# Scan stage: 32 channels of four states per tile, states summed by 32-column products, channel chunk as the outer loop

## What was changed

The 128 partitions of a unit now hold 32 channels of four states. The chunk of 128 channels is the outer loop; within it go four groups of four states, and in each group four units of 32 channels. `delta` and `du` are stored to DRAM by channel and loaded four times over, once for each quarter of the partitions, chunk by chunk into two slots. TensorE sums the four states of a unit by a 128x32 product into one of four column groups of `y_ps`, which shrinks to two banks; `decay` grows from two banks to four, and `hc` shrinks to one group. The direct term comes from a product with a diagonal of D, the B rows are loaded once for a segment, and the steps are moved.

```diff
+JS = 4
+NJ = P // JS
+GROUP_S = DS // JS
+CUNITS = GROUP_S * JS
+QUADN = CH * GROUP_S
 RING = 8
-DRING = 2
-BRING = 8
-QS = 4
+DRING = 4
...
+    "PE": [(3, "O", 0), (7, "O", 1), (11, "X", 0), (11, "direct", 0), (13, "X", 1), (15, "X", 2), (17, "X", 3), (21, "Z", 0),
+           (23, "Z", 1), (23, "P", 0), (25, "T", 0), (27, "T", 1), (27, "direct", 1), (29, "T", 2), (31, "T", 3),
+           (35, "Z", 2), (37, "Z", 3), (43, "direct", 2), (59, "direct", 3)],
+    "ACT": [(13, "X", 0), (15, "X", 1), (17, "X", 2), (19, "X", 3), (22, "silu", 0), (23, "Z", 0),
+            (25, "Z", 1), (26, "P", 0), (28, "T", 0), (30, "T", 1), (32, "T", 2), (34, "T", 3),
+            (36, "abs", 0), (36, "exp", 0), (37, "Z", 2), (38, "one", 0), (39, "Z", 3), (40, "ln", 0), (42, "silu", 1),
+            (46, "apply", 0)],
+    "DVE": [(2, "skip", 3), (5, "O", 0), (9, "O", 1), (14, "conv", 0), (16, "conv", 1), (18, "skip", 0), (18, "conv", 2),
+            (20, "conv", 3), (26, "P", 0), (29, "LN", 0), (33, "LN", 1), (34, "skip", 1), (42, "soft", 0), (43, "soft", 1),
+            (44, "soft", 2), (50, "skip", 2)],
+    "Pool": [(36, "root", 0), (50, "u", 0), (50, "u", 1), (50, "u", 2), (50, "u", 3)],
 }
-SSM_BEHIND = ("skip", "O", "LN", "root", "apply")
+SSM_BEHIND = ("O", "LN", "root", "apply")
 SSM_OWN = ("direct",)
...
-        delta = [s.sb(f"delta{v}", [P, CH, SEG]) for v in range(2)]
-        du = [s.sb(f"du{v}", [P, CH, SEG]) for v in range(2)]
+        delta = s.sb("delta", [P, CH, SEG])
+        du = s.sb("du", [P, CH, SEG])
+        delta_s = s.sb("delta_s", [P, 2, JS, SEG])
+        du_s = s.sb("du_s", [P, 2, JS, SEG])
...
-        hc = s.sb("hc", [P, RING, SEG])
-        b_sb = s.sb("b_sb", [P, BRING, SEG])
+        hc = s.sb("hc", [P, JS, SEG])
+        b_sb = s.sb("b_sb", [P, 2, GROUP_S, SEG])
...
-        y_ps = s.ps("y_ps", [P, CH, SEG])
...
+        y_ps = s.ps("y_ps", [P, 2, SEG])
...
+                def store_channels(rows, row, t, out, n):
+                    sp.dma_start(rows[bass.ds(row, DI)].rearrange("(c p) n -> p c n", p=P), t[:]).then_inc(out, 16)
+                    sp.wait_ge(out, n * 16 + 16)
+                def load_states(t, rows, row, slot, landed):
+                    for j in range(JS):
+                        sp.dma_start(t[j * NJ:(j + 1) * NJ, slot],
+                                     rows[bass.ds(row, P)].rearrange("(a p) n -> p a n", p=NJ)).then_inc(landed[slot], 16)
+                def chunk(row, slot):
+                    load_states(delta_s, delta_rows, row, slot, delta_in)
+                    load_states(du_s, du_rows, row, slot, du_in)
+                def prepare(n, v, b_row, row, freed):
+                    sp.wait_ge(soft_done, n * 3 + 3)
+                    store_channels(delta_rows, row, delta, delta_out, n)
+                    sp.sem_inc(delta_seen, 1)
+                    if freed is not None:
+                        sp.wait_ge(carry_done, freed)
+                    load_states(delta_s, delta_rows, row, 0, delta_in)
+                    sp.wait_ge(u_done, n * CH + CH)
+                    store_channels(du_rows, row, du, du_out, n)
+                    load_states(du_s, du_rows, row, 0, du_in)
...
+                    if not (isinstance(n, int) and n == 0):
+                        sp.wait_ge(carry_done, used[0])
+                    chunk(rows[1], 1)
+                    sp.wait_ge(carry_done, used[1])
+                    chunk(rows[2], 0)
+                    if more:
+                        store_b(n + 1, b_row)
+                        load_b(1 - v, b_row)
+                    sp.wait_ge(carry_done, used[2])
+                    chunk(rows[3], 1)
                     if xT_ahead:
                         sp.wait_ge(z_filled, n * CH + 2 * CH)
                         load_xT(n + 2)
-                    load_b(n, 3, rows[3], rows[2])
                     if more:
-                        store_b(n + 1, rows[4])
-                        load_b(n + 1, 0, rows[4], rows[3])
+                        prepare(n + 1, 1 - v, b_row, rows[4], used[3])
                     if behind:
                         store(n - 1)
+                        sp.wait_ge(stored, n * 16 + 16)
                         load_x2(n)
...
-                        st, c = k // CH, k % CH
-                        if c == 0 and st:
-                            pe.wait_ge(hc_done, n * DS + st)
-                            self.spread_c(n, v, st)
-                        if k >= CH:
-                            self.add(n, k - CH)
...
+                        q = k // JS
+                        if k % JS == 0 and q:
+                            pe.wait_ge(hc_done, n * QUADN + q)
+                            self.spread_c(v, q)
+                            self.add(n, q - 1)
...
-                    def add(self, n, k):
-                        st, c = k // CH, k % CH
-                        pe.wait_ge(hc_done, n * DS + st + 1)
-                        if st == 0 and not (isinstance(n, int) and n == 0):
-                            pe.wait_ge(skip_done, n * CH + c + 1 - CH)
-                        pe.matmul(y_ps[:, c], ident_f[:], hc[:, k % RING], start=(st == 0), stop=(st == DS - 1)
-                                  ).then_inc(add_done, 1)
...
+                    def add(self, n, q):
+                        c, g = q // GROUP_S, q % GROUP_S
+                        pe.wait_ge(hc_done, n * QUADN + q + 1)
+                        if g == 0 and not (isinstance(n, int) and n == 0 and c < 2):
+                            pe.wait_ge(skip_done, n * CH + c - 1)
+                        for j in range(JS):
+                            mm = pe.matmul(y_ps[j * NJ:(j + 1) * NJ, c % 2], adds[:], hc[:, j],
+                                           start=(g == 0), stop=(g == GROUP_S - 1))
+                        mm.then_inc(add_done, 1)
...
-                        pe.wait_ge(direct_done, n * CH + c + 1)
-                        pe.matmul(y_ps[:, c], ident_f[:], pre[:, c], start=False, stop=False).then_inc(direct_added, 1)
+                        pe.matmul(y_ps[:, c % 2], d_diag[:, c], xc[v][:, c], start=False, stop=False).then_inc(direct_added, 1)
...
-                        st, c = k // CH, k % CH
-                        if k == 0:
-                            act.wait_ge(soft_done, n * 3 + 3)
+                        c, j = k // CUNITS, k % JS
+                        if k % CUNITS == 0:
+                            act.wait_ge(delta_in[c % 2], n * 2 * JS * 16 + (c // 2 + 1) * JS * 16)
                         act.wait_ge(scan_done, n * UNITS + k + 1 + RING - DRING)
-                        act.activation(decay[:, k % DRING], delta[v][:, c], ACT.Exp, scale=a_neg[:, c, st:st + 1]
+                        act.activation(decay[:, k % DRING], delta_s[:, c % 2, j], ACT.Exp, scale=a_neg[:, k:k + 1]
                                        ).then_inc(decay_done, 1)
...
+                        r = q * JS % RING
+                        dve.wait_ge(scan_done, n * UNITS + q * JS + JS + RING)
+                        dve.wait_ge(c_filled, n * QUADN + q + 1)
+                        dve.wait_ge(add_done, n * QUADN + q + 1)
+                        dve.tensor_tensor(hc[:], h[:, r:r + JS], c_ps[:].unsqueeze(1).broadcast_to([P, JS, SEG]),
                                           ALU.mult).then_inc(hc_done, 1)
...
+                    def skip(self, c, n, v):
+                        dve.wait_ge(add_done, n * QUADN + (c + 1) * GROUP_S + 1)
+                        if c == 0 and not (isinstance(n, int) and n == 0):
+                            dve.wait_ge(o_filled, n * 2 + 1)
+                        dve.wait_ge(silu_done, n * 2 + 2)
+                        dve.tensor_tensor(yt[:, c], y_ps[:, c % 2], sz[v][:, c], ALU.mult).then_inc(skip_done, 1)
...
+                        c, g, j = k // CUNITS, k // JS % GROUP_S, k % JS
                         if k == 0:
-                            pool.wait_ge(u_done, n * CH + CH)
-                        if k % (QS * CH) == 0:
-                            pool.wait_ge(b_in[st // QS % 2], n * 32 + st // QS // 2 * 16 + 16)
+                            pool.wait_ge(b_in, n * JS * 16 + JS * 16)
+                        if k % CUNITS == 0:
+                            pool.wait_ge(du_in[c % 2], n * 2 * JS * 16 + (c // 2 + 1) * JS * 16)
                         pool.wait_ge(scan_done, n * UNITS + k + 1)
-                        pool.tensor_tensor(drive[:, k % RING], du[v][:, c], b_sb[:, st % BRING], ALU.mult
+                        pool.tensor_tensor(drive[:, k % RING], du_s[:, c % 2, j], b_sb[:, v, g], ALU.mult
                                            ).then_inc(drive_done, 1)
```

## What the kernel has to compute

```python
xz = x @ W_in
x_b, z = jnp.split(xz, 2, axis=-1)
xc = _silu(conv4(x_b))                       # causal, four taps
proj = xc @ W_xproj
delta = softplus(proj[..., :16] @ W_dt + b_dt)
B_in, C_in = proj[..., 16:32], proj[..., 32:]
A_bar = jnp.exp(delta[..., None] * -jnp.exp(A_log))
Bx = delta[..., None] * B_in[:, :, None, :] * xc[..., None]
def step(h, ins):
    a_t, bx_t, c_t, xc_t = ins
    h = a_t * h + bx_t
    return h, jnp.einsum('bds,bs->bd', h, c_t) + D_param * xc_t
y = scan(step) * _silu(z)
out = y @ W_out
```

## Where the time went without the edit

| | before |
|---|---|
| time, median of 3 runs | 3260.88 us (3256.96 to 3265.1) |
| the profiled execution: its own time / its span | 3259.73 / 3257.9 us |
| mean granted TensorE clock | 0.877 of full speed |
| busy in the span: TensorE, VectorE, ScalarE, GpSimd | 2473.0, 2212.6, 1484.6, 902.9 us |
| first scan begins / last scan begins | 1819.8 / 2968.9 us |

### Its profile

The page is one execution under the profiler, slowest core; times in us unless marked ns, Lnnn a source line. Parts: engine busy times, 40 slices in busy tenths (PEclk is TensorE's granted clock), DMA queues, the critical chain, the costliest instruction groups (busy, mean ns, idle before and its releaser), DMA issues. The chain is left out here.

```text
span 3257.9 us, 38270 instructions
## 1 busy us (share of the span) xinstructions
PE 2473.0 (76%) x11290; PEld 1166.2 (36%) x11291; DVE 2212.6 (68%) x2499; ACT 1484.6 (46%) x2579; POOL 902.9 (28%) x709
## 2 busy tenths in 40 slices
PE   7479998999999682699944477677767768674787
PEld 4123332333332162466631123233232323232455
DVE  1677776777773052122243799998999999996786
ACT  3026666666667510122212555554555454542443
POOL 3000000000000002100030556656565656572554
PEclk9569999999999886899976789897888888887899
DMA  5930321132000196101153000101011110111010
GB/s 182 161 147 8 41 38 23 23 38 32 14 12 15 44 263 207 55 29 32 32 168 122 18 33 33 52 33 39 33 39 43 42 46 26 39 52 47 20 39 33
DMA packets 133833, 191.74 MB, mean 59 GB/s; under 512 B 34202, under 2 KB 101274, under 8 KB 128554
## 3 DMA queue, kind: packets, MB, share of 16 engines
q1 hardware_dynamic: 124562, 160.99, 19.3%
q10 hardware_dynamic: 6032, 20.37, 1.6%
q0 software_dynamic: 3072, 8.39, 0.8%
HBM read 134.40 MB, written 55.31 MB: 58 GB/s over the span
## 5 line engine op out<-in xcount | busy, mean ns | idle before, releaser
L435 DVE TENSOR_REDUCE att_mx<-att_mx_ps 128x1 f32<-128x1024 f32 (+5 forms) x704 | 662.9, 978 | 238.7 <-PE att_mx_ps L315 157.4
L400 ACT ACTIVATE att_prob<-att_st_ps 128x512 f32<-128x512 f32 (+3 forms) x1280 | 602.8, 536 | 416.4 <-PE att_st_ps L315 254.9
L1608 POOL TENSOR_TENSOR ssm_drive<-ssm_du,ssm_b_sb 128x512 f32<-128x512 f32 x512 | 648.8, 1295 | 332.6 <-DVE ssm_h L1516 332.5
L1427 ACT ACTIVATE ssm_decay<-ssm_delta,ssm_a_neg 128x512 f32<-128x512 f32 x512 | 350.0, 690 | 506.1 <-DVE ssm_h L1516 505.0
L1516 DVE TENSOR_TENSOR_SCAN ssm_h<-ssm_decay,ssm_carry,ssm_drive 128x512 f32<-128x512 f32 x448 | 549.2, 1266 | 40.5 <-ACT ssm_decay L1427 36.3
L1347 PE MATMUL ssm_y_ps<-ssm_hc,all_ident_f 128*128 128x512 f32 x1024 | 549.5, 687 | 0.4 <-DVE ssm_hc L1526 0.4
L328 PE MATMUL att_mx_ps<-att_ka,att_qa 96*128 96x512 bf16 (+3 forms) x1280 | 383.8, 376 | 89.1 <-DVE att_mx L435 47.2
L346 PE MATMUL att_st_ps<-att_qa,att_ka 99*128 99x512 bf16 (+3 forms) x1280 | 391.7, 352 | 26.5 <-ACT att_prob L400 12.3
L771 POOL DMA_INDIRECT sorted_rows<-all_x,all_pos x32 | 31.0, 968 | 1206.8 <-issue 1206.8
L1347 PEld LDWEIGHTS ssm_y_ps<-ssm_hc,all_ident_f 128*128 128x128 f32 x1024 | 232.7, 228 | 261.6 <-issue 254.0
L359 PE MATMUL att_acc_ps<-att_prob,att_va 128*32 128x512 f32 (+3 forms) x2560 | 298.4, 540 | 0.0
(11 more groups left out here) (207 smaller groups left out, 2826.1 us busy)
## 6 DMA issues: line engine op xcount, KB each, us to landing
ssm_b_sb<-b_rows SPq DMA_DIRECT2D x32, 1024.0 KB, 4.8
att_qa<-qk_parts SPq DMA_DIRECT2D x48, 256.0 KB, 10.1
moe_w<-in_ew ACTq DMA_DIRECT2D x1, 8192.0 KB, 23.4
ctx_rows<-att_num SPq DMA_DIRECT2D x32, 256.0 KB, 2.0
wo_num<-ctx_rows SPq DMA_DIRECT2D x8, 1024.0 KB, 7.2
wo_inv<-inv_rows SPq DMA_DIRECT2D x32, 256.0 KB, 9.5
moe_w<-in_ew SPq DMA_DIRECT2D x1, 8192.0 KB, 40.6
sorted_rows<-all_zero ACTq DMA_DIRECT2D x5, 1024.0 KB, 28.1
```

The source lines that it names most:

```text
L400: act.activation(prob[:, e % PRING, c0:SEG], st_ps[:, e % 3, c0:SEG], ACT.Exp, scale=HD ** -0.5).then_inc(exp_done, 1)
L435: dve.tensor_reduce(mx[:, heads[0]:heads[-1] + 1, i, int(t0 > 0)], src, AX.X, ALU.max).then_inc(mx_read, 1)
L1427: act.activation(decay[:, k % DRING], delta[v][:, c], ACT.Exp, scale=a_neg[:, c, st:st + 1]).then_inc(decay_done, 1)
L1608: pool.tensor_tensor(drive[:, k % RING], du[v][:, c], b_sb[:, st % BRING], ALU.mult).then_inc(drive_done, 1)
```

## Forecast, written ahead of the run

VectorE was taken to set the pace in the scan stage, so only its waits could shrink. The terms -33 + 14 - 5 - 3 + 7 gave about -20 us: 3242 us, range 3218 to 3272.

## Timing with the edit

Change in run time: +0.38%.

The time went from 3260.7 us (3255.67 to 3265.28) to 3272.57 us (3261.98 to 3284.64), medians of 19 runs each: 1.0038 times the time before, with a 95% interval of 1.0028 to 1.0047. The kernel became slower by about 12 us.

The account below looks back on a forecast made before the run.

Parts of the forecast that it names:

- the round trip ahead of the first scan: Before the first scan: storing and loading delta and du through DRAM takes about 19 us, 5 overlapped, adding 14 us.
- The shorter X chain: Before the first scan: a shorter chain of X steps returns about 5 us.
- the first term: Scan stage: with four decay banks, about 33 us of VectorE's 43.3 us of waits for ScalarE's decay go.
- take no work from VectorE: Scan stage: VectorE keeps 512 scans and 128 products, other operations keep number and shape; time can come only from its waits.
- the new waits: Scan stage: new waits on the single hc buffer and f_ps add 7 us.
- TensorE's saved work: Scan stage: products summing y fall from 549.5 us to about 60, off the path; a lower clock costs a few us.
- The end: After the last product: one gating operation instead of four saves some 3 us.
- The named way to the other side: Seven segment boundaries: du's round trip comes late, 7 us each, 49 us, giving 3290 us; chance of slower 0.20.

## Afterwards

### Why the prediction was wrong

The forecast was 3242 us, faster; 3272.57 us came, slower. Its sum was: 33 us less waiting for the decay thanks to four banks, 14 more for the round trip of delta and du ahead of the first scan, 5 less for a shorter X chain, 3 less at the end, 7 more for new waits.

**The main cause of the measured outcome** is the round trip ahead of the first scan together with a gain in the segments that didn't come. With the first chunk loaded ahead from zeros, so that it makes no trip, the time was 3255.95 us, level with before (ratio 0.9994). The trip was priced at 14 us, by the 4.8 us of a like transfer, and added 15.1 to VectorE's wait there (21.59 us for 6.46). The shorter X chain was priced at 5: the start without that wait took 71.3 us before, 67.9 after, and 63.1 to 68.7 in all traces of the changed kernel and its variants. The sum of the two was forecast at 9 us and is 11.8 between the two executions compared. That step was about right.

**The step that failed is the first term**: that most of VectorE's waits for the decay would go because ScalarE may run four units ahead. They went from 43.3 to 46.3 us, and the scanning took 1148.3 us where it had taken 1149.1. The changed step table takes the lead away before it can help. At unit 39 ScalarE must copy the fourth Z product, which TensorE has behind a sum that needs VectorE to have weighed the group of units 32 to 35. ScalarE stands 5.89 us there in the third segment, has no lead left, and the Ln and the second Silu behind it, each between two table loads, stop VectorE again. Over the whole scanning ScalarE stood 49.1 us for Z products, where it had stood 10.1 before the change. I had asked how far ScalarE *may* run ahead, and not, step by step through the new table, what each step waits for.

The mechanism of the term holds, and its size was not set too high. With the copy and the second Silu placed later on ScalarE the time was 3233.46 us and the waits for the decay 9.7 us, 33.6 below those of the kernel before. With the same order and the banks put back to two it was 3278.65, so four banks are worth 45 us in that order. In the order of the change two banks took 3271.35 us, the same as four. The better of the two orders for each ring gives 3271.35 and 3233.46, a difference of 38 us. With the Silu alone placed later the time was 3268.16 us, so most of the gain needs the copy moved.

The table loads are part of the weight of those steps: the changed order has 42 of them within the scanning, at 1283 ns, where the old one had 28, as the two Silu activations no longer stand together. They don't decide by themselves: the kernel of 3233.46 us has the same 42. The Trainium skill ("ScalarE: Activation LUTs", *What ACT_TABLE_LOAD costs*) gives a load about 1283 ns, and the trace agrees. The Trainium skill adds there a drain that makes a switch about 2.66 us; here the load began as the activation before it ended (2217.55 and 2217.56 us) and the next activation 1.29 us after the load did (2217.56 to 2218.85 us), and the measurement decides.

**Two things the sum lacked.** The change was said to take no work from VectorE; the number and shape of its operations stayed, yet within the scanning it worked 1076.0 us instead of 1093.2, most of it in the 84 convolution operations, 76.6 us for 93.2. Why they became faster no run shows. Against that its idle time within the scanning grew by 16.4 us. Of these 3.0 are the decay; 7.4 are new waits ahead of splitting the B and C rows, 3.1 are ahead of the gating, and the rest is small. So the new waits were about 13 us, not 7, and with the convolution as slow as before the loss would, by this estimate, have been larger.

**That TensorE's saved work brings nothing was right**, though its own numbers were wrong. The forecast set 1024 recorded instructions against 512 products; the trace records 1024 in both kernels, two for each of the 512 products. They cost 215.9 us, not 60. The granted clock fell from 0.87 to 0.67 between 1835 and 2975 us, and the Z product in question took 3.78 us at a granted clock of 0.50, where one of the same shape took 1.98 us at 1.00 (from 1857.96 us). With idle products filled in, the clock was 0.82 over the same stretch and the time 3271.98 us, unchanged.

**The end** was to save 3 us with one gating operation instead of four. The output products began 1.7 us sooner after the last weighing, but the first half of them took 6.22 us at a granted clock of 0.59, instead of 3.72 at 1.00. From the last scan to the end it is 288.9 us for 289.0.

**The named way to the other side**, that du's round trip comes late at each segment boundary, didn't happen: GpSimd waits for these loads 1.3 us in all. In the segments the transfers do hide.

### What to carry to other kernels

In this kernel a deeper ring between two engines helped only once no instruction in the producer's own queue waited, through a third engine, for the engine that it feeds. So list for each step what it waits for, and put steps that depend on the consumer's progress where the lead is still whole or after the next long operation has started. A layout that needs a trip through DRAM can hide it in a steady loop (1.3 us of waiting in all the segments here) and still pay it in full once, ahead of the first iteration (15.1 us); price that start by itself. And the releaser that a profile names can be an event that the waiting instruction did not need: a 3.92 us wait here bore GpSimd's name, while ScalarE's decay ended 0.1 us before it was over. Check in the kernel which event the instruction asks for.

### What the runs showed that I had not expected

Moving two entries of ScalarE's table, the copy of the fourth Z product and the second Silu, with the same instructions on every engine, took the kernel from 3272.57 to 3233.46 us, more than three times the loss that the change made. And doubling the decay ring was worth nothing (3271.35 us with two banks, 3272.57 with four) or 45 us (3278.65 and 3233.46), by the place of one 0.6 us copy and the Silu that follows it.
